# Routed rows sorted by expert on TensorE and appended by the sync engine instead of scattered by GpSimd

### What is the reference?

```python
v = layernorm(x)
agg = segment_sum(v[src] * edge_weight[:, None], dst, num_segments=6250)
h = agg + epsilon * v
h = relu(layernorm(h @ w1.T + b1) * g1 + beta1)          # 256 -> 512
h = relu(layernorm(h @ w2.T + b2) * g2 + beta2)          # 512 -> 256
x1 = x + h
xt = layernorm(x1)
probs = softmax(xt @ Wr + br)                            # 8 experts
top_p, top_idx = top_k(probs, 2)
weights = top_p / top_p.sum(-1, keepdims=True)
xe = layernorm(xt) * ln_g[e] + ln_b[e]                   # for each expert e
y[e] = gelu(xe @ W1[e] + b1[e]) @ W2[e] + b2[e]          # 256 -> 1024 -> 256
out = x1 + sum over the two chosen e of weights * y[e]
```

### What was edited?

For 23 of the 25 pairs GpSimd no longer scatters. VectorE builds for each tile two 128x128 permutation matrices, and two TensorE products put the tile's 256 routed rows (each node twice) in order of their experts. ScalarE copies them out of PSUM, the sync engine stores them to a staging tensor in DRAM, and then appends eight blocks of 128 rows from there to the eight queues, DRAM to DRAM; of a block the rows past an expert's own are overwritten by the next append. A row carries four extra numbers instead of two, from which the expert tile works out its weight and its destination in three small VectorE operations. The expert tiles of these pairs are planned 14 beats later (76 instead of 62 after the pair's start). The last two pairs are still scattered.

```diff
-FIRST_MOE = 62
+FIRST_MOE = 76
+LATE_MOE = 62
 LAST_MOE = 44
 MOE_EVERY = 16.5
 TAIL_EVERY = 6
 LAST_PACE = 0.8
 MAYBE = 4
+SCATTERED = 2
...
+        self.NS = self.NQ - SCATTERED
+        self.sorted_upto = [0] + [p[-1] + 1 for p in self.pairs[:self.NS]]
...
-                at = self.beat[q] + (LAST_MOE if q == self.NQ - 1 else FIRST_MOE)
+                at = self.beat[q] + (LAST_MOE if q == self.NQ - 1 else FIRST_MOE if q < self.NS else LATE_MOE)
...
-    ROW = D + 2
+    ROW = D + 4
+    DEST, FIRST, SECOND, EXTRA = D, D + 1, D + 2, D + 3
...
+    stage = [nc.dram_tensor(f"sorted_rows{i}", (3 * P, ROW), F32, kind="Internal").ap() for i in range(2)]
...
+        picks = hidden.rearrange("p (t n) -> p t n", t=2)[:, :, 0:2 * P]
...
-                if q == 1:
+                if q == 0:
                     yield at + pace * 27
                     sp.wait_ge(s_ring, 1)
+                    for i in range(2):
+                        sp.dma_start(stage[i][2 * P:3 * P, :], pad[:, :]).then_inc(s_tail_clear, 16)
                     sp.dma_start(queue[E * CAP:E * CAP + P, :], pad[:, :]).then_inc(s_pad_rows, 16)
+                if q < NS:
+                    for i in range(m):
+                        yield at + 42 + 2 * i
+                        sp.wait_ge(s_copied, tiles[i] + 1)
+                        if q:
+                            sp.wait_ge(s_appended, 16 * E * tiles[0])
+                        sp.dma_start(stage[i][0:2 * P, :].rearrange("(b p) n -> p b n", p=P), rows[:, i, 1, :, :]).then_inc(s_staged, 16)
+                    for i in range(m):
+                        for e in range(E):
+                            yield at + 47 + (10 * i + 1.25 * e)
+                            if e == 0:
+                                sp.wait_ge(s_staged, 16 * (tiles[-1] + 1))
+                                sp.wait_ge(s_tail_clear, 32)
+                                if tiles[i]:
+                                    sp.wait_ge(s_appended, 16 * E * tiles[i])
+                            k = i * E + e
+                            source = sp.value_load(at_stage[0:1, k:k + 1], min_val=0, max_val=2 * P)
+                            n = sp.value_load(at_queue[0:1, k:k + 1], min_val=0, max_val=E * CAP)
+                            sp.dma_start(queue[bass.ds(n, P), :], stage[i][bass.ds(source, P), :]).then_inc(s_appended, 16)
 
             def load_rows(j):
                 q = plan.pair_of[j]
-                for r in range(2):
-                    done = sum(ROUTED * len(plan.pairs[n]) for n in range(r, q + 1, 2))
-                    if done:
-                        sp.wait_ge(s_sent[r], 16 * done)
+                sp.wait_ge(s_appended, 16 * E * plan.sorted_upto[min(q, NS - 1) + 1])
+                for n in range(NS, q + 1):
+                    sp.wait_ge(s_sent[n % 2], 16 * ROUTED * len(plan.pairs[n]))
...
-                act.wait_ge(s_rows, q + 1)
-                nc.scalar.copy(rows[:, q % 2, 1, 0:m, 0:D], rows[:, q % 2, 0, 0:m, 0:D]).then_inc(s_rows2, 1)
+                if q >= NS:
+                    act.wait_ge(s_rows, q + 1)
+                    act.wait_ge(s_staged, 16 * plan.sorted_upto[NS])
+                    nc.scalar.copy(rows[:, q % 2, 1, 0:m, 0:D], rows[:, q % 2, 0, 0:m, 0:D]).then_inc(s_rows2, 1)
                 yield at + pace * 31
                 act.wait_ge(s_shift, q + 1)
                 nc.scalar.activation(scores[:, 0:m * E], work[:, 0:m * E], ACT.Exp).then_inc(s_exp, 1)
+                if q < NS:
+                    for i, t in enumerate(plan.pairs[q]):
+                        yield at + 41 + 2 * i
+                        act.wait_ge(s_sorted, t + 1)
+                        if q:
+                            act.wait_ge(s_staged, 16 * plan.pairs[q][0])
+                        for b in range(2):
+                            ins = nc.scalar.copy(rows[:, i, 1, b, :], node[b][:, 0:ROW])
+                        ins.then_inc(s_copied, 1)
...
+                if q == NS:
+                    yield at + 47
+                    pool.wait_ge(s_appended, 16 * E * plan.sorted_upto[NS])
                 for i in range(m):
                     for c in range(ROUTED):
                         if q < NQ - 1 or i + c == 0:
                             yield at + (48 if q < NQ - 1 else 31) + 2 * i + c
                         if i == 0 and c == 0:
                             pool.wait_ge(s_slot, q + 1)
-                            pool.wait_ge(s_rows2, q + 1)
+                            pool.wait_ge(s_rows2, q - NS + 1)
...
-                pool.indirect_dma_start(out, bass.IndirectOffsetOnAxis(ap=x_in[:, j % X_RING, D:D + 1].bitcast(I32), axis=0), y_sb[:, j % 2, :], None,
+                pool.indirect_dma_start(out, bass.IndirectOffsetOnAxis(ap=goes_to[:, j % X_RING:j % X_RING + 1], axis=0), y_sb[:, j % 2, :], None,
...
-            weave([pair(q) for q in range(NQ)] + [tile_out(j) for j in range(plan.SURE)], step, ET)
+            weave([pair(q) for q in range(NS, NQ)] + [tile_out(j) for j in range(plan.SURE)], step, ET)
...
                     pe.wait_ge(s_slot, q)
+                    pe.wait_ge(s_copied, plan.sorted_upto[min(q, NS)])
...
-                nc.tensor.matmul(node[0][:, 64:64 + m * E], ones, both[:, 0:m * E], start=True, stop=True).then_inc(s_count, 1)
+                ins = nc.tensor.matmul(node[0][:, 64:64 + m * E], ones, both[:, 0:m * E], start=True, stop=True)
+                if q >= NS:
+                    ins.then_inc(s_count, 1)
+                    return
+                for c in range(ROUTED):
+                    ins = nc.tensor.matmul(node[0][:, 96:96 + m * E], ones, below[:, c, 0:m * E], start=(c == 0), stop=(c == ROUTED - 1))
+                ins.then_inc(s_count, 1)
+                for i, t in enumerate(tiles):
+                    yield at + 40 + 2 * i
+                    if i == 0:
+                        pe.wait_ge(s_picks, q + 1)
+                    if t:
+                        pe.wait_ge(s_copied, t)
+                    for b in range(2):
+                        ins = nc.tensor.matmul(node[b][:, 0:ROW], picks[:, i, b * P:(b + 1) * P], rows[:, 0, 0, i, :], start=True, stop=True)
+                    ins.then_inc(s_sorted, 1)
...
-                if q >= 2:
-                    dve.wait_ge(s_sent[r], 16 * sum(ROUTED * len(plan.pairs[n]) for n in range(r, q, 2)))
...
+                    if q < NS:
+                        dve.tensor_tensor(te(below[:, c, 0:mE]), over_tiles(rank, m), over_experts(key_top[:, c, 0:m]), ALU.is_lt)
...
-                for c in range(ROUTED):
-                    dve.tensor_tensor(rows[:, r, c, 0:m, D + 1], share[:, c, 0:m], denom[:, 0:m], ALU.mult)
-                    ins = dve.tensor_copy(rows[:, r, c, 0:m, D].bitcast(I32), token_no[:, tiles[0]:tiles[0] + m])
-                chain(ins)
+                if q < NS:
+                    chain(dve.tensor_tensor(share[:, 0, 0:m], share[:, 0, 0:m], share[:, 1, 0:m], ALU.subtract))
+                    dve.tensor_copy(rows[:, 0, 0, 0:m, DEST], token_no[:, tiles[0]:tiles[0] + m])
+                    dve.tensor_scalar(rows[:, 0, 0, 0:m, FIRST], key_top[:, 0, 0:m], -1.0, float(E), ALU.mult, ALU.add)
+                    dve.tensor_tensor(rows[:, 0, 0, 0:m, SECOND], share[:, 1, 0:m], denom[:, 0:m], ALU.mult)
+                    chain(dve.tensor_tensor(rows[:, 0, 0, 0:m, EXTRA], share[:, 0, 0:m], denom[:, 0:m], ALU.mult))
+                else:
+                    for c in range(ROUTED):
+                        dve.tensor_copy(rows[:, r, c, 0:m, DEST], token_no[:, tiles[0]:tiles[0] + m])
+                        dve.memset(rows[:, r, c, 0:m, FIRST], 0.0)
+                        dve.memset(rows[:, r, c, 0:m, EXTRA], 0.0)
+                        ins = dve.tensor_tensor(rows[:, r, c, 0:m, SECOND], share[:, c, 0:m], denom[:, 0:m], ALU.mult)
+                    chain(ins)
...
-                seen, in_all = node[0][:, 32:32 + mE], node[0][:, 64:64 + mE]
-                dve.tensor_copy(place[:, 0:E], running[:, :])
+                seen, in_all, start = (node[0][:, a:a + mE] for a in (32, 64, 96))
+                if q < NS:
+                    dve.wait_ge(s_appended, 16 * E * tiles[0])
+                begin = at_queue if q < NS else place
+                dve.tensor_copy(begin[:, 0:E], running[:, :])
                 chain(dve.tensor_tensor(running[:, :], running[:, :], in_all[:, 0:E], ALU.add))
                 if m == 2:
-                    dve.tensor_copy(place[:, E:2 * E], running[:, :])
+                    dve.tensor_copy(begin[:, E:2 * E], running[:, :])
                     chain(dve.tensor_tensor(running[:, :], running[:, :], in_all[:, E:2 * E], ALU.add))
-                chain(dve.tensor_tensor(place[:, 0:mE], place[:, 0:mE], seen, ALU.add))
+                if q < NS:
+                    chain(dve.tensor_copy(at_stage[:, 0:mE], start))
+                chain(dve.tensor_tensor(place[:, 0:mE], at_stage[:, 0:mE] if q < NS else place[:, 0:mE], seen, ALU.add))
```

(55 more changed lines are left out.)

### What does the profiler show before the change?

How to read it: one execution, slowest core, us unless ns; L and a number is a source line. 1 busy time by engine, 2 the same in 40 slices (tenths; PEclk the granted TensorE clock), 3 DMA queues, 4 the chain that set the end, 5 groups by cost and what they waited for, 6 DMA issues and landing times.

```text
span 2607.9 us, 36162 instructions
## 1 busy us (share of the span) xinstructions
PE 2065.3 (79%) x9654; PEld 1611.9 (62%) x9654; DVE 1222.8 (47%) x4360; ACT 681.6 (26%) x1545; POOL 1813.2 (70%) x1818
## 2 busy tenths in 40 slices
PE   1777778778888887977878887887877887987896
PEld 0334445566666666766566776766755766765785
DVE  6345446446446445536445545544635544634210
ACT  4001011213312322313213322322312312323342
POOL 1777777777777777777777777777777777773121
PEclk9677778889988988989888888988988888988898
DMA  8944343555555555554555555555555556454563
GB/s 298 325 121 118 111 150 110 169 173 167 166 176 151 171 168 170 151 176 139 175 170 160 160 170 168 152 168 171 168 172 145 157 164 190 128 164 134 159 197 84
DMA packets 205721, 428.08 MB, mean 164 GB/s; under 512 B 37264, under 2 KB 123408, under 8 KB 205520
## 3 DMA queue, kind: packets, MB, share of 16 engines
q0 software_dynamic: 96912, 237.85, 33.0%
q1 hardware_dynamic: 107456, 186.79, 21.8%
q10 hardware_dynamic: 1152, 1.06, 0.1%
HBM read 378.52 MB, written 47.03 MB: 163 GB/s over the span
## 4 chain that ended last, share of the span: by engine, by line
POOL 34%; PE 31%; DMA 14%; issue 14%; DVE 3%; ACT 1%; ACTq 1%; DVEq 0%; SPq 0%; POOLq 0%
POOL gathered L501 28%; DMA gathered<-normed_nodes,src_sb 14%; PE window L567 11%; PE down_bank L659 8%; PE up L648 7%; POOL expert_queues L513 3%; POOL out L523 3%; PE node L591 2%; PE node L609 1%; DVE select L788 1%; DMA w_all<-x 0%; ACT w_all L386 0%; PE node L584 0%; PE xt_bank L636 0%; DVE agg L820 0%
## 5 line engine op out<-in xcount | busy, mean ns | idle before, releaser
L501 POOL DMA_INDIRECT gathered<-normed_nodes,src_sb x1612 | 1551.2, 962 | 544.3 <-issue 504.4
L567 PE MATMUL window<-gathered,select 128*128 128x256 f32 x3224 | 1081.3, 452 | 446.3 <-DMA gathered<-normed_nodes,src_sb 365.7
L567 PEld LDWEIGHTS window<-gathered,select 128*128 128x128 f32 x3224 | 637.1, 220 | 751.7 <-issue 488.5
L788 DVE TENSOR_SCALAR select<-const,rel_sb,wgt_sb 128x128 f32<-128x128 f32 x1612 | 542.8, 364 | 950.0 <-PE window L567 920.0
L648 PEld LDWEIGHTS up<-xt,w_now 128*128 128x128 f32 x3296 | 428.3, 205 | 45.7 <-ACT xt L442 26.7
L648 PE MATMUL up<-xt,w_now 128*128 128x128 f32 x3296 | 431.1, 289 | 16.6 <-ACT xt L442 16.2
L659 PE MATMUL down_bank<-w_all,hid_t 128*128 x1648 | 413.9, 397 | 6.4 <-issue 3.7
L659 PEld LDWEIGHTS down_bank<-w_all,hid_t 128*128 128x128 f32 x1648 | 323.5, 200 | 64.7 <-issue 18.8
L453 ACT ACTIVATE hid_t<-up,small 128x128 f32<-128x128 f32 x824 | 235.6, 369 | 359.8 <-PE up L648 347.5
L523 POOL DMA_INDIRECT out<-y_sb,x_in x103 | 165.6, 1607 | 184.0 <-DVE y_sb L996 159.6
L442 ACT ACTIVATE xt<-xt_bank,small 128x128 f32<-128x128 f32 x206 | 83.7, 454 | 779.7 <-issue 652.6
(11 more groups left out here) (140 smaller groups left out, 1109.7 us busy)
## 6 DMA issues: line engine op xcount, KB each, us to landing
w_now<-expert_w SPq DMA_DIRECT2D x103, 1024.0 KB, 6.3
gathered<-normed_nodes,src_sb POOLq DMA_INDIRECT x1612, 2.8
x_in<-expert_queues SPq DMA_DIRECT2D x103, 129.0 KB, 3.9
bias<-expert_b SPq DMA_DIRECT2D x103, 128.0 KB, 6.2
w_all<-expert_w SPq DMA_DIRECT2D x8, 1024.0 KB, 16.5
w_all<-x SPq DMA_DIRECT2D x7, 896.0 KB, 11.8
normed_nodes<-w_all SPq DMA_DIRECT2D x7, 896.0 KB, 5.6
own_terms<-w_all SPq DMA_DIRECT2D x7, 896.0 KB, 12.3
```

The costliest lines, as they stand in the source:

```text
L501: pool.indirect_dma_start(gathered[:, n % RING, :], None, x_scratch, bass.IndirectOffsetOnAxis(ap=src_sb[:, n:n + 1], axis=0)).then_inc(s_ ...
L567: nc.tensor.matmul(window[i % 2][:, 0:D], select[:, n % SELS, :], gathered[:, n % RING, :], start=(n % WINDOW == 0), stop=(n + 1 == edge_s ...
L788: dve.tensor_scalar(select[:, n % SELS, :], iota, rel_sb[:, n:n + 1], wgt_sb[:, n:n + 1], ALU.is_equal, ALU.mult).then_inc(s_select, 1)
```

### What were the times without the change?

| | us |
|---|---|
| kernel before, median of 3 | 2608.62 (2608.25 to 2608.72) |
| the profiled execution | 2609.67, span 2607.9 |
| PE busy | 2065.3 (79%) |
| DVE busy | 1222.8 (47%) |
| ACT busy | 681.6 (26%) |
| POOL (GpSimd) busy | 1813.2 (70%) |

### What happened to the run time?

New time over old: 0.9632, so faster.

| | before | after |
|---|---|---|
| median, us | 2608.43 | 2510.79 (2509.26 to 2512.77) |
| span of the profiled execution, us | 2607.9 | 2510.1 |
| gather stage: start to the end of the last gather, us | 2366.2 | 2264.2 |
| tail: the rest of the span, us | 241.7 | 245.9 |
| mean granted TensorE clock | 0.870 | 0.912 |

The ratio is 0.9632 (95% interval 0.9618 to 0.9645): 3.7% faster. The gather stage lost 102.0 us, the tail gained 4.2.

A forecast was written before the change was run, and what follows sets the result against it. The prediction took GpSimd to set the pace while gathers run. From 2608.6 us it took 115 for scatters, gave back 15 for TensorE's waits and 5 for the tail: about 2514 us, range 2490 to 2560.

The forecast's parts named there:

- The main cause: GpSimd while gathers run: 90 scatters taken away, each 0.979 us plus 0.30 us of issue, remove 115 us.
- The tail: Tail: expert tiles start 14 beats later, about one more lands there at 7 us, partly hidden; 5 us given back.
- The give-back in the gather stage: Where expert tiles and pairs crowd, TensorE falls a full ring behind and sometimes waits for VectorE's permutations: 15 us.
- The slack of TensorE: While gathers run, TensorE's 366 us of waits for gathered rows shrink to 190 us; GpSimd still leads on average.
- The sorting products: TensorE: two products for each of 45 tiles, judged by a window product's 0.67 us, add about 60 us.
- The counter-case: Sync engine's ordered queue: 360 appends delay expert tiles' weights and rows, 145 us lost, about 2639 us; slower: chance 0.07.

### Why the time came out as forecast, and which cause was misjudged

The kernel went from 2608.43 to 2510.79 us (ratio 0.9632), against a forecast of 2514 us with a range of 2490 to 2560.

**The main cause: GpSimd's instruction stream sets the length of the gather stage (all up to the last gather; the rest is the tail), and 90 scatters left it.** The forecast took 115 us for them, 0.98 us of work and 0.30 us of issue each. The trace shows 88.2 + 27.4 = 115.6 us gone, and the gather stage 102.0 us shorter. With 90 scatters put back into spare tensors beside the sort, the kernel took 2615.67 us (1.0031 of the kernel before), and the gather stage ended at 2366.6 us, within half a microsecond of where it ended before the change. That run had the sort, the appends and the later expert tiles, so none of these made the gain by itself; it also shows that TensorE's clock did not, since its mean granted clock was 0.902 without a gain, 0.912 with it and 0.870 before.

**The tail, forecast 5 us longer: 4.2 us.** The later start of the expert tiles moved one output add from the gather stage (80 to 79) into the tail. With only this later start in the kernel before, the tail grew by 3.8 us and the whole kernel took 1.0008 of its time, as the gather stage ended 4.7 us earlier. So the tail's growth was forecast rightly, but the later start cost nothing in all: the forecast left out what the stage gets back.

**The give-back in the gather stage, forecast 15 us: 18.6 us, but by another cause than the one named.** The forecast said that TensorE would fall a full ring behind (16 buffers, by which GpSimd's gathers may run ahead) and wait for VectorE's permutations. Neither is where the time went. GpSimd's waits ahead of gathers put down to TensorE sum to 34.4 us, none over 0.3 us, as short as the issue itself, and 39.3 us before. TensorE waited 2.2 us for permutations. The loss stands at the output adds, where GpSimd waits 23.2 us for expert outputs. The origin of this wait is the sync engine: an append (the copy of 128 sorted rows into one expert's queue) costs it about 1.9 us (two register loads and a DMA issue), so a pair's 16 appends last some 31 us without interruption, about 39 us with the other issues and waits between them. The rows of the pair's first expert tile are loaded only behind them, and only when the last append has landed: the sync engine's waits for this sum to 64.4 us, which the forecast's sum did not count. TensorE, in order, stops for these rows (78.7 us in all), and what follows is late. With only the first expert tile of each pair planned 8 beats later (a beat is one gather step), the stops fell to 8.2 us and GpSimd's waits for outputs to 2.7 us. The gather stage ended 14.5 us earlier, the tail grew by 3.0, and the kernel took 0.9584 of the kernel before. This run moved the tile's work along with its loads, so it shows the two together. That the 15 us forecast and the 18.6 measured lie so close, with different causes, is luck.

**The slack of TensorE, forecast as 366 - 115 - 60 = 190 us, was the wrong measure.** The sorting products took 51.2 us (forecast 60), yet TensorE's total busy time fell from 2065.3 to 2011.9 us, since window products (the sums over gathered rows) became shorter (452 to 425 ns) beside a higher granted clock, and 274.8 us of waits for gathers were left. These could not be drawn on freely. With each sorting product done twice the kernel took 43.5 us longer, and with as many extra products spread evenly over the gather steps (62.5 us of busy time) 22.8 us longer. By the plan, the output adds tie GpSimd to TensorE somewhat more closely than the ring does: GpSimd adds a tile's output 23 beats after its start, TensorE's last product for it stands at beat 11, VectorE's step at 13, so a lead of more than some ten gathers turns into a wait, where the ring, freed four buffers at a time, allows 12 to 16. But the ring is close behind: with the adds planned 7 beats later GpSimd's waits for outputs went, its waits for the ring grew from 34.4 to 56.9 us, the gather stage ended only 5.7 us earlier, and the kernel took 2505.38 us.

**The counter-case, the sync engine's order delaying the expert tiles, was the right danger, and the place of the loads decides its price.** It was put at 2639 us. In the change it cost no more than the 18.6 us above. But with all expert tiles planned 84 beats after the pair instead of 76, the kernel took 2613.35 us, since more loads of rows now fell behind the next pair's appends, and deeper among them: TensorE stopped 185.1 us for rows and GpSimd waited 117.4 us for outputs in the gather stage. With the loads of rows of each pair's second to fourth tile alone moved ahead of the appends, the same kernel took 2501.53 us. So the place of these loads among the appends is worth about 112 us.

The Trainium skill, "DMA: Bandwidth & Descriptors", section "Latency and other measured facts", gives a `tensor_load` a floor of about 600 ns; in this trace the sync engine's register loads from on-chip memory ahead of an append take a median of 272 and 267 ns (lowest 260), so the measurement decides. The Trainium skill, "DMA: Bandwidth & Descriptors", section "Issuing engines are not separate DMA queues", says that the time an engine needs to start a DMA is usually small beside the DMA. Here an append takes 1.9 us of the sync engine, 0.54 us of it the DMA's issue, where a load of 130 KB of rows lands in a median of 4.3 us; one append is small, but sixteen in order on one engine delay the rows.

What stays open: how much of the cost of extra TensorE work, 22.8 us when spread, would vanish with output adds and loads both placed better. That wasn't tried.

### What carries over to other kernels?

When an engine's stream has no waits longer than its issue gap over thousands of microseconds, an instruction taken off it is worth at most its busy time plus that gap (here 115.6 us, of which 97.6 were left), and putting dummies of it back tests it. Look then for where the freed engine meets the next one: the tightest coupling comes first (here the output add, some ten beats), and the next one behind it (here the ring) limits what loosening it brings. Idle time of another engine in total is not slack where the work stands. Work moved to an engine that only issues DMAs takes a place in an ordered queue: check which loads now stand behind it, and what waits for them.

### What did the runs show of the hardware that was not expected?

- An append with two offsets read from a tensor costs the sync engine about 1.9 us: two register loads of 0.27 us, about 0.17 us of register work behind each, and a DMA issue of 0.54 us, where the load of rows with one such offset takes 0.35 us to issue; the rest is in between. The transfers added 95.33 - 47.03 = 48 MB of writes, and the DMA share of the steady stage rose from 0.56 to 0.66, but gathers cost GpSimd no more (960 instead of 962 ns each).
- TensorE's mean granted clock, a mix of its two levels, rose from 0.870 to 0.912 with the change; window products took 425 instead of 452 ns. It was 0.881 with only the expert tiles later in the kernel before, and 0.902 (window products 434 ns) with the scatters put back into the changed kernel, both at no gain in time, so most of the rise came without a shorter kernel. Why it rose stays open: TensorE was busy 84% of the steady stage instead of 82%, with fewer waits for gathers.
